# A graph network on one core: the edge sums start six turns earlier, and the second scatter is placed elsewhere among the gathers

### Which function is being tuned?

```python
xn = _layernorm(x, axis=-1)
# graph part: a weighted sum of source rows into each destination
msgs = edge_vals[:, None] * xn[edge_src]
agg = jax.ops.segment_sum(msgs, edge_dst, num_segments=N)
...
# mixer part: four layers of linear attention and feed-forward over the same rows
for i in range(4):
    h = _layernorm(x, ln1_g[i], ln1_b[i])
    x = x + _linear_attn(h, Wq[i], Wk[i], Wv[i], Wo[i], bo[i])
    h = _layernorm(x, ln2_g[i], ln2_b[i])
    x = x + (gelu(h @ W1[i] + b1[i]) @ W2[i] + b2[i])
```

### What was edited?

Two schedules, both only in where work stands, are replaced. The batches of sums begin in turn 12 of pass 2 instead of turn 18: one a turn up to the end of pass 2, one and two in turn and then two a turn in pass 3, two a turn in pass 4 (before: spread evenly over all turns from turn 18 of pass 2 on, 1.86 a turn). And the scatters of the second order that stand among the gathers are now 64 after batch 4 and eight after each of batches 9, 12, ..., 42 (160 in all), instead of eight after each of batches 4, 9, ..., 104 (168 in all); `start`, where the following stages take up the scatter, goes from 168 to 160.

```diff
     in_message = 80
-    first, turns = NCH + 1 + 18, 3 * (NCH + 1) + NCH
-    even = [(i + 1) * NB // (turns - first) - i * NB // (turns - first) for i in range(turns - first)]
-    share = [0] * first + even + [0]
-    plan = [list(range(e - k, e)) for e, k in zip(itertools.accumulate(share), share)]
+    share = [[0] * (NCH + 1), [0] * 12 + [1] * 14, [1, 2] * 6 + [2] * 14, [2] * NCH + [0]]
+    ends = list(itertools.accumulate(itertools.chain(*share)))
+    plan = [list(range(e - k, e)) for e, k in zip(ends, itertools.chain(*share))]
     works = [None] + [plan[p * (NCH + 1):(p + 1) * (NCH + 1) + 1] + [[]] for p in range(4)]
-    share_of = {n: 2 * FOUR for n in range(GR - 1, NB - GR, 5)}
+    share_of = {n: 2 * FOUR for n in range(9, 45, 3)}
+    share_of[GR - 1] = 16 * FOUR
     until = dict(zip(sorted(share_of), itertools.accumulate(share_of[n] for n in sorted(share_of))))
     start = max(until.values())
```

### Where does the old version spend its time?

One profiled execution on the slowest core, in us unless ns is written; L12 is line 12 of the kernel. 1 busy time (PEld: TensorE's weight loads), 2 busy tenths in 40 slices (PEclk: granted clock), 3 DMA queues, 4 the chain that ended last, 5 costly groups with the idle time before them and its releaser, 6 DMA issues. The chain is left out here.

```text
span 6081.6 us, 90819 instructions
## 1 busy us (share of the span) xinstructions
PE 5286.0 (87%) x25856; PEld 4449.7 (73%) x25856; DVE 3353.6 (55%) x8788; ACT 2917.1 (48%) x7114; POOL 4052.3 (67%) x7506
## 2 busy tenths in 40 slices
PE   5579998999999999888977999996777777777899
PEld 2468887888778888777766888884456666666688
DVE  8667775444545554333325555554657666666641
ACT  6345554555555555444534333333445555555444
POOL 1677787777777776777747777775457777777000
PEclk8789999999999999999988999996889999999999
DMA  2321112113433333333454122213223333335300
GB/s 68 90 78 51 45 48 63 46 46 101 120 96 97 104 99 110 100 99 98 101 78 143 53 54 59 55 43 98 76 69 100 100 100 103 100 100 95 95 28 34
DMA packets 378215, 493.26 MB, mean 81 GB/s; under 512 B 97664, under 2 KB 315640, under 8 KB 375288
## 3 DMA queue, kind: packets, MB, share of 16 engines
q0 software_dynamic: 135008, 236.92, 16.4%
q1 hardware_dynamic: 242712, 250.54, 14.1%
HBM read 385.16 MB, written 102.04 MB: 80 GB/s over the span
## 5 line engine op out<-in xcount | busy, mean ns | idle before, releaser
L2048 POOL DMA_INDIRECT messages_g<-h_rows,edges_record x880 | 836.6, 951 | 388.5 <-issue 230.2
L305 POOL DMA_INDIRECT edges_g<-xn_rows,edges_idx x880 | 856.7, 974 | 317.7 <-issue 234.3
L248 POOL DMA_INDIRECT sorted_dst<-edges_record,edges_place x784 | 795.4, 1015 | 372.8 <-issue 228.4
L248 POOL DMA_INDIRECT sorted_src<-edges_record,edges_place x784 | 769.6, 982 | 287.9 <-issue 217.3
L277 POOL MEMSET edges_idle<- 128x96 f32 x4160 | 768.6, 185 | 191.2
L1235 PE MATMUL mixer_y_ps<-mixer_w,mixer_g 128*125 128x256 f32 x3200 | 752.4, 389 | 54.1 <-ACT mixer_g L1381 53.9
L1224 PE MATMUL mixer_f_ps<-mixer_f_out,mixer_w 128*128 128x250 f32 x3200 | 751.3, 378 | 4.8 <-issue 3.6
L1235 PEld LDWEIGHTS mixer_y_ps<-mixer_w,mixer_g 128*125 128x125 f32 x3200 | 608.4, 193 | 150.7 <-ACT mixer_g L1381 61.1
L1224 PEld LDWEIGHTS mixer_f_ps<-mixer_f_out,mixer_w 128*128 128x128 f32 x3200 | 603.1, 192 | 72.2 <-issue 5.9
L2220 PE MATMUL messages_s_ps<-messages_g,messages_one 128*128 128x257 f32 x1760 | 455.8, 403 | 92.2 <-DVE messages_one L2131 88.2
L326 DVE TENSOR_TENSOR edges_acc<-edges_acc,mixer_s_ps 128x257 f32 x440 | 186.3, 423 | 500.0 <-PE mixer_s_ps L345 421.1
(11 more groups left out here) (543 smaller groups left out, 10621.8 us busy)
## 6 DMA issues: line engine op xcount, KB each, us to landing
mixer_q<-qT SPq DMA_DIRECT2D x100, 250.0 KB
mix_rows<-mixer_rows SPq DMA_DIRECT2D x100, 250.0 KB
qT<-mixer_qT SPq DMA_DIRECT2D x75, 250.0 KB, 2.8
mixer_rows<-mix_rows SPq DMA_DIRECT2D x75, 250.0 KB
edges_g<-xn_rows,edges_idx POOLq DMA_INDIRECT x880, 3.0
messages_g<-h_rows,edges_record POOLq DMA_INDIRECT x880
sorted_dst<-edges_record,edges_place POOLq DMA_INDIRECT x784
sorted_src<-edges_record,edges_place POOLq DMA_INDIRECT x784
```

What stands on the lines that cost most here:

```text
L248: self.nc.gpsimd.indirect_dma_start(self.orders[s][0], bass.IndirectOffsetOnAxis(self.place[s][:, j:j + 1], 0), self.record[s][:, j, :], N ...
L305: self.nc.gpsimd.indirect_dma_start(self.g[n % GR][:, j, 0:D], None, self.table_d, bass.IndirectOffsetOnAxis(self.idx[:, t:t + 1], 0)).the ...
L2048: self.nc.gpsimd.indirect_dma_start(self.g[n % GR][:, j, :], None, self.table_d, bass.IndirectOffsetOnAxis(self.idx[:, t:t + 1], 0)).then_inc(
```

### How fast was the old version?

| | |
|---|---|
| time, median of 3 | 6083.38 us (6076.91 to 6094.09) |
| profiled execution | 6083.38 us, span 6081.6 us |
| PE busy | 5286.0 us (87%) |
| POOL busy | 4052.3 us (67%) |
| DVE busy | 3353.6 us (55%) |
| ACT busy | 2917.1 us (48%) |

### Did it help?

New time over old: 1.0146, so slower.

The kernel after takes 6172.57 us (median of 4, 6167.79 to 6177.44) beside 6081.69 us for the kernel before on the same chip: a ratio of 1.0146, 95% interval 1.0129 to 1.0164, so about 91 us slower. Its profiled execution took 6203.18 us (span 6201.4); of the 120 us that it stands above the profiled execution of before, 92 are there when the mixer's last store is issued (3253.5 against 3161.2 us), 7 of them from ahead of the mixer's second pass, and the rest grows behind the stage of the change. None of the four timed executions took more than 6177.44 us, so that rest belongs for the most part to this one execution.

A forecast was written before the change was run, and what follows sets the result against it. GpSimd was taken to set when the first sums can run and to be the slower engine in pass 4; +134 + 32 - 65 = +101 us, less a little from buffered batches, gave 6180 us, range 6145 to 6215.

The forecast's parts named there:

- 134 us more than before: Pass 2, turn 11: ScalarE asks for scaling at 1283.9 instead of 1417.6 us, before gathers land, losing 134 us.
- The second hole: Pass 2, batch 5: gathered behind the 64 scatters, it lands near 1590 but is wanted at 1556: 30 to 35 us more.
- The price of a turn with one batch: Pass 2: a turn takes 22.3 us, and 25.4 with one batch, counted as eight matmuls of 0.38 us.
- What pass 4 gives back: Pass 4 without scatters: TensorE's idle time shrinks by about 50 us and the clock gives 15, 65 us in the sum.
- the total of sums: All passes: the total of sums is unchanged by the change, with no term in the forecast's sum.
- Eight more scatters behind the mixer: Stages behind the mixer: eight more scatters move there, costing 0 to 12 us.
- The rival: Pass 4 and part of pass 3: GpSimd-bound, earlier scatters return all 166 us, about 6075 us; chances 0.03 faster, 0.03 same.

### Why was the prediction right?

The change was forecast to take 6180 us (6145 to 6215), slower with a chance of 0.94, and took 6172.57, a ratio of 1.0146 to before (1.0129 to 1.0164): slower, clear of the noise, though by less than two per cent.

**The main cause is the early start.** The sums were asked for six turns (six times 22.28 us) before the first gathers can land, and GpSimd's first gather starts at 1409 us in the kernel after and at 1416 in the one before: it comes behind the first scatter, which the change leaves alone. ScalarE, in order, stands still for 130.0 us at the first batch instead of 11.0 us, and everything behind it with it; from 1300 to 1420 us TensorE, VectorE and ScalarE have no busy time at all.

With only the turns changed and the old scatters kept, the wait was 143.9 us, pass 2 grew by 123 us and the kernel took 6235.19 us, 147 us more than before. With the old turns and only the scatters changed it took 6111.18 us, 23 us more than before. So the new turns cost 147 us beside the old scatters and 68 us (91 - 23) beside the new ones. With the start back in turn 18, and the scatters put later to suit it, the wait was 3.4 us and pass 2 took 652 us, against 657 before and 802 after; but the kernel took 6080.13 us, only 66 us less than the 6146.22 us of the one that starts early with its scatters dealt out in lots of eight, since pass 3, now with eight scatters behind every second batch, became 48 us longer. With that placing of the scatters, taking the early start away gave back about half of its wait.

The step "134 us more than before" was measured as 119 in the profiled execution of after and as 133 in the two other kernels that start early (143.9 - 11.0): how far GpSimd has come when the mixer reaches turn 11 moves by 10 us and more from one execution to the next (its first gather starts 376.5 us behind the start of pass 2 in the kernel after, and 389.5 to 390.9 us behind it in those two and in the kernel before). That ScalarE doesn't run a later activation past one that waits is also what the Trainium skill says ("TensorE: Matmul & The Clock Gate", in the section "Architectural detail: the array is 16× 32×32, not 1× 128×128", where it comes to the queues: ScalarE and VectorE are strict first-in, first-out); the trace agrees, since the third and fourth pair of the mixer's activations of that turn ran at 1425.08 us, right behind the scaling at 1421.88.

**The second hole, 30 to 35 us, was 34.5.** GpSimd needs 1.53 us for a gather or scatter with its pauses, so with 40 gathers and 64 scatters between them batch 5 should land 104 x 1.53 = 159 us behind batch 0; its scaling started 160.1 us behind that of batch 0 (1581.99 against 1421.88), and ScalarE had asked for it 34.5 us earlier, 125.6 us behind batch 0, where the forecast had 127. With the block dealt out in lots of eight the hole was gone and the kernel 58 us above before instead of 91. The price of a turn with one batch was put at 25.4 us, 22.3 plus eight matmuls of 0.38 us. The turn took 25.8 us, but the term was counted wrong: each of a batch's eight matmuls has two records of 0.38 us in the trace (1760 for 110 batches), sixteen records are 6.1 us, and they overlap, so that TensorE is busy with them for 3.9 us a batch (427.5 us for all in the kernel before). That it came out near was luck.

**What pass 4 gives back, 65 us, was right for its cause but not as it was split up.** With the scatters away from pass 4 and its 47 batches in the turns of before, it took 621.0 instead of 689.5 us: 68.5 us. The kernel after got only 50.6 of that, because it also puts 50 batches there, two in each turn: 18 us more (638.9 - 621.0). GpSimd needs 24.6 us for two batches even without scatters (two times 12.3), and that still set the pace once the buffered batches were used up: the mixer's stores stand 23.1 us apart early in pass 4 of the kernel after and 25.0 us later, and ScalarE waited 44.7 us for gathers there, against 86.4 before and 9.3 with 47 batches. Pass 3, with 46 batches instead of 49, is 8.7 us shorter in return (14.9 and 14.6 us in the two other kernels that have 46 there; where the difference of 6 us went is not shown), and pass 2 is 144.5 us longer where its two waits, less the 11 us of before, are 153.5. The prediction counted the total of sums as unchanged, which is so, and let no term of its own stand for where they lie. Of its 65 us it put 50 on TensorE's idle time and 15 on the clock; measured were 35 us of idle time (85.5 to 50.2) and 15 us of busy time in spite of 48 more matmul records, at a granted clock of 0.98 instead of 0.93 (1 is full speed, 2.4 GHz).

**Eight more scatters behind the mixer, 0 to 12 us.** From the mixer's last store to the first gather of the second layer the kernel before took 1003.4 us. With the scatters as before and only the turns changed it took 1003.2; the four kernels with eight scatters more behind the mixer took 1007.0 to 1018.0. So they cost 4 to 15 us in these single profiled executions, too uneven to give one figure; the forecast's sum had nothing for them.

**The rival, that GpSimd binds so much that earlier scatters give back all that is lost at the start, falls.** It would have given back all of the 166 us that the forecast had for the two holes; the return was at most 68.5 us, against 153.5 lost. In the kernel after GpSimd waited 189.1 us for free buffers, 106 more than before: the time that it could have used was there before pass 4, and the five buffers don't let it be stored.

Summed, waits of +153.5 and pass 4's -50.6, with -9 each in passes 2 and 3, are the +85 us of the profiled stage, and the timed kernel is 91 us slower. The forecast's sum was +101, from +134, +32 and -65. That the total came within 8 us of the measured time is in part luck: in the profiled execution the first wait was 15 us smaller than its term and pass 4 gave back 14 us less, which cancel, and the 18 us from passes 2 and 3 had no term.

### What carries over to other kernels?

Before work is asked for earlier on an in-order engine, find when its input can first exist (here 1422 us: the first gather starts at 1409, set by another engine's queue, and the batch is there 12.8 us later) and compare it with when the consumer will ask (1291 us). For the time between them all engines that hang on that queue stand still, and the work that was brought forward starts no sooner. How much of it the whole kernel loses depends on what the producer does in that time: here GpSimd went on while the mixer stood, and when the early start was taken away a later pass became 48 us longer, so that 66 us were won and not 129. A producer's side work is best dealt out in lots that fit the time left over in a turn: with five buffers, 64 scatters in one place made a wait of 34.5 us that eight at a time did not, and eight behind every second batch cost 48 us in a pass whose turns take two batches.

### What did the runs show of the hardware?

- A second batch in a turn cost more than the first. A turn of pass 2 takes 22.3 us without sums and 25.8 with one batch (stores at 1649.86, 1675.62 and 1701.44 us in the kernel after), but 30.6 with two (stores at 1501.41, 1532.13 and 1562.65 in the kernel before): 3.5 us for the first and 4.8 for the second. By these prices 14 batches in 14 turns are 8 us cheaper than in 8 turns, six of which have two (6 x 1.3), and the kernel after shows 9 (153.5 us of waits, 144.5 us of time in pass 2).
- A gather's instruction takes 0.95 us in the median, and batch 0's eight take 12.1 us with the pauses (1409.13 to 1421.26, where the next batch's first starts); in the kernel after ScalarE began to scale batch 0 12.8 us after the first instruction started (1409.1 to 1421.9), and 1.9 us after the eighth had ended (1419.97). The Trainium skill ("Perfetto Trace Analysis", in the section "DMA Instruction — SWDGE (GPSIMD)") says that such an instruction ends in the profile when its descriptors are written and not when the data have landed; the trace agrees, with 3.0 us in the median from issue to landing in the kernel before.
